# Layer 0's chosen experts in blocks of 128 dispatched rows instead of 256

### Which function is being tuned?

```python
x = hidden_states.reshape(-1, h)                       # 4096 x 256
shared = silu(x @ shared_gate_w.T) * (x @ shared_up_w.T) @ shared_down_w.T
logits = x @ router_weight.T                           # 8 experts
top_v, top_i = top_k(softmax(logits), 2)
cw = ...                                               # the two weights, zero for other experts
gate, up = split(einsum('th,eih->eti', x, gate_up_proj))   # 256 -> 2 x 128
per_expert = einsum('eti,ehi->eth', silu(gate) * up, down_proj)  # 128 -> 256
out = einsum('eth,te->th', per_expert, cw) + sigmoid(x @ shared_expert_gate_w.T) * shared
```

### What does the change do?

The blocks become 71 of 128 rows. Each block's loads, transposes, splits and products are half as large; a row of the block table now stands for 128 rows. There are still six buffers of loaded rows, each half as large, and the load of block s still waits for block s-6 to be scaled. Output buffers are six of 128 rows instead of four of 256. The scaling, before shared by both engines in each block, is done by ScalarE for even blocks and by VectorE for odd ones; VectorE copies the target rows of all. The eight weight pieces are placed every eight blocks instead of every four.

```diff
-BLOCKS = T * K0 // (2 * P) + E0 - 1
+BLOCKS = T * K0 // P + E0 - 1
-            NX, NY0 = 6, 4
+            NX, NY0 = 6, 6
             def x_rows(s):
-                return rows0[:, 2 * (s % NX):2 * (s % NX) + 2, :]
+                return rows0[:, s % NX, :]
+            def y_done(s):
+                return s // 2 + 1, s + 1
+            def wait_written(eng, s):
+                on_act, on_dve = y_done(s)
+                eng.wait_ge(y_act, YA + on_act)
+                eng.wait_ge(y_dve, YD + on_dve)
...
                     for s in range(BLOCKS):
                         if s >= NX:
-                            sp.wait_ge(y_act, YA + s - NX + 1)
-                            sp.wait_ge(y_dve, YD + s - NX + 1)
+                            wait_written(sp, s - NX)
                         row = sp.value_load(rowtab[0:1, s:s + 1], min_val=0, max_val=PAD0)
-                        sp.dma_start(x_rows(s), slots0_d[bass.ds(row, 2 * P), :].rearrange("(b p) w -> p b w", p=P))\
+                        sp.dma_start(x_rows(s), slots0_d[bass.ds(row, P), :])\
                           .then_inc(in_x[s % NX], 16)
...
                     def block_out(s):
-                        act.wait_ge(down_mm, U0 + s + 1)
-                        want(act, moved[s % NY0], sent_before(s))
-                        act.activation(y_rows(s, 0), bank[:, 2 + s % 2, 0:D], ACT.Copy, scale=x_rows(s)[:, 0, D + 1:D + 2])\
-                           .then_inc(y_act, 1)
+                        if s % 2 == 0:
+                            act.wait_ge(down_mm, U0 + s + 1)
+                            want(act, scattered[s % NY0], sent_before(s))
+                            act.activation(y_rows(s), bank[:, 2 + s % 2, 0:D], ACT.Copy, scale=x_rows(s)[:, D + 1:D + 2])\
+                               .then_inc(y_act, 1)
...
                     def block_out(s):
-                        want(dve, moved[s % NY0], sent_before(s))
-                        dve.tensor_copy(tgt0[:, s % NY0, :], x_rows(s)[:, :, D:D + 1].bitcast(I32).rearrange("p b a -> p (b a)"))
-                        dve.wait_ge(y_act, YA + s + 1)
-                        dve.tensor_scalar(y_rows(s, 1), bank[:, 2 + s % 2, D:2 * D], x_rows(s)[:, 1, D + 1:D + 2], None, ALU.mult)\
-                           .then_inc(y_dve, 1)
+                        want(dve, scattered[s % NY0], sent_before(s))
+                        target = dve.tensor_copy(tgt0[:, s % NY0:s % NY0 + 1], x_rows(s)[:, D:D + 1].bitcast(I32))
+                        if s % 2:
+                            dve.wait_ge(down_mm, U0 + s + 1)
+                            target = dve.tensor_scalar(y_rows(s), bank[:, 2 + s % 2, 0:D], x_rows(s)[:, D + 1:D + 2], None, ALU.mult)
+                        target.then_inc(y_dve, 1)
...
                     def block_rows(s):
                         pe.wait_ge(in_x[s % NX], XIN + 16 * (s // NX + 1))
                         want(pe, ln_xT, XT + s - 1 if s > 1 else 0)
-                        for b in range(2):
-                            for k in range(KD):
-                                last = pe.transpose(bank[:, s % 2, (k * 2 + b) * P:(k * 2 + b + 1) * P],
-                                                    x_rows(s)[:, b, k * P:(k + 1) * P], ident[:])
+                        for k in range(KD):
+                            last = pe.transpose(bank[:, s % 2, k * P:(k + 1) * P], x_rows(s)[:, k * P:(k + 1) * P], ident[:])
                         last.then_inc(ln_T, 1)
```

More of the change, by code:

```diff
@@ L623, in build @@
             outrow0 = sb("outrow0", [P, TILES * K0], I32, at=two)
-            tgt0 = sb("targets0", [P, NY0, 2], I32, at=two)
+            tgt0 = sb("targets0", [P, NY0], I32, at=two)
             lg = sb("logits", [P, 2, CT, R0], at=two)
@@ L646, in build @@
             slotk0 = sb("slotk0", [P, CT * K0], at=two)
-            thr = sb("thresholds", [1, T // (2 * P)], at=two)
+            thr = sb("thresholds", [1, T // P], at=two)
             blk = sb("block_numbers", [1, BLOCKS], at=two)
             cnt = sb("counts", [1, E0], at=two)
-            over = sb("over_threshold", [1, E0, T // (2 * P)], at=two)
+            over = sb("over_threshold", [1, E0, T // P], at=two)
             nblk = sb("expert_blocks", [1, E0], at=two)
@@ L694, in build @@
             y_dve, YD = s_out, CHUNKS
+            scattered = [*moved, *y0_in]
             in_x, in_e = x_in[0:NX], x_in[NX:NX + 2]
@@ L699, in build @@
             XT, XHI, LNT = 2 * (QB + CHUNKS), 2 * CHUNKS, QB + CHUNKS
-            moved_to = [16 * CT * K0 * len(range(i, CHUNKS, 3)) for i in range(3)] + [0]
+            moved_to = [16 * CT * K0 * len(range(i, CHUNKS, 3)) for i in range(3)] + [0] * 3
             def unit_cols(u):
@@ L708, in x_rows, with y_rows @@
             def x_rows(s):
-                return rows0[:, 2 * (s % NX):2 * (s % NX) + 2, :]
-            def y_rows(s, b):
-                return rows0[:, 2 * NX + 2 * (s % NY0) + b, 0:D]
+                return rows0[:, s % NX, :]
+            def y_rows(s):
+                return rows0[:, NX + s % NY0, 0:D]
+            def y_done(s):
[4 more added lines that the diff above has]
+                eng.wait_ge(y_dve, YD + on_dve)
             def dmas(q):
@@ L740, in sent_before @@
             def sent_before(s):
-                return moved_to[s % NY0] + 32 * (s // NY0)
+                return moved_to[s % NY0] + 16 * (s // NY0)
             with nc.Block() as block:
@@ L805, in _ @@
                         if s >= NX:
-                            sp.wait_ge(y_act, YA + s - NX + 1)
-                            sp.wait_ge(y_dve, YD + s - NX + 1)
+                            wait_written(sp, s - NX)
                         row = sp.value_load(rowtab[0:1, s:s + 1], min_val=0, max_val=PAD0)
-                        sp.dma_start(x_rows(s), slots0_d[bass.ds(row, 2 * P), :].rearrange("(b p) w -> p b w", p=P))\
+                        sp.dma_start(x_rows(s), slots0_d[bass.ds(row, P), :])\
                           .then_inc(in_x[s % NX], 16)
-                        if s % 4 == 1 and 2 * CHUNKS + s // 4 < PIECES:
-                            load_part(2 * CHUNKS + s // 4)
+                        if s % 8 == 1 and 2 * CHUNKS + s // 8 < PIECES:
+                            load_part(2 * CHUNKS + s // 8)
                     for par in range(2):
@@ L839, in _ @@
                     ln_rstd_job(pool, QB, 0)
-                    pool.iota(thr[:], pattern=[[2 * P, T // (2 * P)]], base=0, channel_multiplier=0,
+                    pool.iota(thr[:], pattern=[[P, T // P]], base=0, channel_multiplier=0,
                               allow_small_or_imprecise_dtypes=True).then_inc(consts0, 1)
@@ L877, in _ @@
                     for s in range(BLOCKS):
-                        pool.wait_ge(y_act, YA + s + 1)
-                        pool.wait_ge(y_dve, YD + s + 1)
-                        for b in range(2):
[L881 to L884, removed]
+                        wait_written(pool, s)
+                        pool.indirect_dma_start(
+                            y0_d, bass.IndirectOffsetOnAxis(ap=tgt0[:, s % NY0:s % NY0 + 1], axis=0),
+                            y_rows(s), None, bounds_check=T * K0 - 1, oob_is_err=False)\
+                            .then_inc(scattered[s % NY0], 16)
                     for i in range(NY0):
-                        pool.wait_ge(moved[i], moved_to[i] + 32 * len(range(i, BLOCKS, NY0)))
+                        pool.wait_ge(scattered[i], moved_to[i] + 16 * len(range(i, BLOCKS, NY0)))
                 @block.scalar
@@ L957, in block_rows @@
                         want(act, gate_mm, U0 + s - 1)
-                        act.activation(x_hi[:, s % 2, :, 0:2 * P], bank[:, s % 2, :].rearrange("p (k t) -> p k t", k=KD), ACT.Copy)\
+                        act.activation(x_hi[:, s % 2, :, 0:P], bank[:, s % 2, 0:D].rearrange("p (k t) -> p k t", k=KD), ACT.Copy)\
                            .then_inc(x_hi_ready, 1)
@@ L963, in block_silu @@
                         act.wait_ge(prod_ready, U0 + s - 1)
-                        act.activation(sg[:, s % 2, 0:2 * P].rearrange("p (b n) -> p b n", b=2),
-                                       bank[:, 4 + s % 2, :].rearrange("p (b n) -> p b n", b=2)[:, :, 0:P], ACT.Silu)\
+                        act.activation(sg[:, s % 2, 0:P], bank[:, 4 + s % 2, 0:P], ACT.Silu)\
                            .then_inc(sg_ready, 1)
@@ L970, in block_hidden @@
                         act.wait_ge(down_mm, U0 + s - 1)
-                        act.activation(act_hi[:, s % 2, 0:2 * P], bank[:, 6 + s % 2, 0:2 * P], ACT.Copy).then_inc(hi_ready, 1)
+                        act.activation(act_hi[:, s % 2, 0:P], bank[:, 6 + s % 2, 0:P], ACT.Copy).then_inc(hi_ready, 1)
                     def block_out(s):
-                        act.wait_ge(down_mm, U0 + s + 1)
-                        want(act, moved[s % NY0], sent_before(s))
```

(55 more changed lines are left out.)

### Where does the old version spend its time?

One profiled execution on the slowest core, in us unless ns is written; L12 is line 12 of the kernel. 1 busy time (PEld: TensorE's weight loads), 2 busy tenths in 40 slices (PEclk: granted clock), 3 DMA queues, 4 the chain that ended last, 5 costly groups with the idle time before them and its releaser, 6 DMA issues. The chain is left out here.

```text
span 1201.8 us, 19226 instructions
## 1 busy us (share of the span) xinstructions
PE 953.7 (79%) x5657; PEld 806.4 (67%) x5657; DVE 645.2 (54%) x2295; ACT 470.2 (39%) x1745; POOL 533.4 (44%) x588
## 2 busy tenths in 40 slices
PE   4779983899899964999737999999999995599810
PEld 3446741778787754888727888888888884587600
DVE  1420033566676652666536788888888874143300
ACT  1344242232222232556424656656666571222200
POOL 0210002245545451666623665445455444267881
PEclk9888795788888896999958999999999996799955
DMA  9354435277868666878487872441330300499867
GB/s 303 118 166 109 133 85 150 53 177 211 202 196 228 179 185 201 261 238 247 129 231 128 206 191 75 142 148 52 113 104 27 104 15 14 135 290 258 155 72 145
DMA packets 156663, 185.54 MB, mean 154 GB/s; under 512 B 15907, under 2 KB 136889, under 8 KB 156562
## 3 DMA queue, kind: packets, MB, share of 16 engines
q1 hardware_dynamic: 87186, 101.80, 29.6%
q0 software_dynamic: 30656, 46.46, 17.8%
q10 hardware_dynamic: 38720, 36.07, 10.0%
HBM read 96.19 MB, written 103.63 MB: 166 GB/s over the span
## 5 line engine op out<-in xcount | busy, mean ns | idle before, releaser
L1619 ACT ACTIVATE att<-bank,mx 128x77 f32<-128x77 f32 x512 | 159.6, 349 | 121.8 <-DVE mx L1683 121.8
L1582 POOL DMA_INDIRECT slots_d<-rows,place x128 | 128.1, 1001 | 76.7 <-DVE place L1771 45.8
L1619 ACT ACTIVATION_READ_ACCUMULATOR att<-bank,mx 128x1 f32 x512 | 118.3, 231 | 0.0
L881 POOL DMA_INDIRECT y_d<-rows,targets x78 | 81.3, 1043 | 66.8 <-DVE rows L1221 45.6
L1843 PE MATMUL bank<-vwo_hi,attT_hi 128*128 128x256 f32 x320 | 93.8, 293 | 0.0
L1844 PE MATMUL bank<-vwo_lo,attT_hi 128*128 128x256 f32 x320 | 90.7, 284 | 0.0
L1845 PE MATMUL bank<-vwo_hi,attT_lo 128*128 128x256 f32 x320 | 90.6, 283 | 0.0
L1698 DVE TENSOR_TENSOR attT_lo<-bank,attT_hi 128x512 fp32r<-128x512 f32 (+2 forms) x128 | 58.5, 479 | 50.4 <-ACT attT_hi L1609 35.9
L1843 PE MATMUL bank<-wqk_hi,xa_hi 128*128 128x462 f32 (+1 forms) x192 | 72.2, 376 | 7.4 <-DVE xa_lo L1688 5.2
L1243 PE MATMUL bank<-wd_hi,act_hi 128*128 128x256 f32 (+1 forms) x206 | 69.8, 339 | 4.7 <-POOL act_lo L849 4.6
L855 POOL DMA_INDIRECT slots_d<-rows,place x64 | 65.8, 1028 | 15.3 <-issue 15.3
(11 more groups left out here) (302 smaller groups left out, 2838.3 us busy)
## 6 DMA issues: line engine op xcount, KB each, us to landing
expert_gate_up<-in_wgu SPq DMA_DIRECT2D x40, 256.0 KB, 4.2
rows<-slots_d SPq DMA_DIRECT2D x39, 260.0 KB, 3.3
slots_d<-zrow SPq DMA_DIRECT2D x8, 1168.0 KB, 11.6
expert_rows<-slots_d SPq DMA_DIRECT2D x32, 292.0 KB, 3.9
x_res<-y_d POOLq DMA_DIRECT2D x14, 512.0 KB, 10.1
expert_down<-in_wd SPq DMA_DIRECT2D x40, 128.0 KB, 4.7
wqk_d<-wqk ACTq DMA_DIRECT2D x32, 154.0 KB, 3.1
vwo_d<-vwo ACTq DMA_DIRECT2D x16, 308.0 KB
```

The costliest lines, as they stand in the source:

```text
L881: pool.indirect_dma_start(y0_d, bass.IndirectOffsetOnAxis(ap=tgt0[:, s % NY0, b:b + 1], axis=0), y_rows(s, b), None, bounds_check=T * K0 - ...
L1582: pool.indirect_dma_start(slots_d, bass.IndirectOffsetOnAxis(ap=place[:, 1 - par, k:k + 1], axis=0), rows[:, 1 - par, :], None, bounds_che ...
L1619: last = act.activation(att[:, par, h * S:(h + 1) * S], bank[:, a, i * S:(i + 1) * S], ACT.Exp, scale=-1.0, bias=mx[:, par, h:h + 1], accu ...
```

### How fast was the old version?

| | before |
|---|---|
| median of 3 runs | 1210.15 us |
| profiled execution | 1203.82 us, span 1201.8 us |
| PE busy | 953.7 us (79%) |
| VectorE busy | 645.2 us (54%) |
| ScalarE busy | 470.2 us (39%) |
| GpSimd busy | 533.4 us (44%) |
| row loads of the stage | 39, 260.0 KB each, median 3.3 us to landing |
| scatters of the stage | 78, from 478.9 us on, the last begun at 602.0 us |

### Did it help?

The edit cost 3.3% of the run time.

| | before | after |
|---|---|---|
| median | 1210.28 us | 1249.47 us |
| runs | 1201.77 to 1223.64, 10 runs | 1243.71 to 1265.75, 10 runs |
| ratio | | 1.0334, 95% interval 1.0297 to 1.0371 |
| profiled span | 1201.8 us | 1247.9 us |

What follows compares the result with a forecast made beforehand. The loop of load, products and scaling was to bind the block stage: 5.75 us per three steps, 1.92 a block, taken as about 2.0. 71 blocks in 142 us, 23 us more, plus about 1 us for the table, gave 1233 us, range 1208 to 1255.

Steps and rivals of the forecast that it cites:

- Slower because loads don't shrink with the step: Block stage: a load waits until block s-3 is scaled and is mostly latency; 0.50 for slower by over 2%.
- a load landed just in time at 256 rows: Block stage before: rows transposed about 3.5 us after the load's issue, where a load takes 2.6 to 5.3 us.
- The load was put at 2.7 us: Buffer loop after the change: a load of half the bytes takes 2.7 us, most of it latency.
- The step of about 2.0 us and the stage of 142 us: Block stage: 1.92 us a block, about 2.0 with load scatter and clock; 71 blocks take 142 us, 23 us more.
- The predicted loop: Three steps of the block stage: products 1.25, release and scaling 0.7, issue 0.8, transposes 0.3, load 2.7; 5.75 us.
- the 0.80 us taken for the issue of a load: Buffer loop: from scaling's end at 541.23 to the load's issue at 542.03; entered as 0.8 us.
- That TensorE's work alone would let a block take 1.4 to 1.5 us: Block stage: by TensorE's work alone a half-size block takes about 1.4 to 1.5 us, 71 of them 99 to 107 us.
- The strongest way to the other side: Block stage: loads land in under 1.6 us, about 1.5 us a block, kernel about 1199 us; no chance of its own.
- The clock: Block stage: may fall when TensorE idles a quarter of the time; with load scatter, lifts 1.92 to about 2.0 us.
- The block table: Block table: its longer operations add about 1 us.

### Why the prediction came out right, and which of its steps were wrong

- **The main cause.** Halving the blocks halves the work of a block but leaves two costs of each block whole, and there are 71 blocks instead of 39. One is the loop through the six buffers of loaded rows: a load can't start before the block six earlier is scaled. With twelve buffers the kernel took 1223.75 us instead of 1249.47, and the excess over the kernel before fell from 39.2 to 16.8 us, by 22.4 us. The other is on TensorE's own queue: each block's expert is read from a table into a register, and the addresses of its weights are worked out from it, with 0.8 us from the start of the read to the first gate product. With constants in place of both (so that the routed experts use other weights) the kernel with twelve buffers went from 1223.75 to 1192.22 us, by 31.5 us. The same replacement in the kernel before took it from 1206.39 to 1199.79 us, by 6.6 us.
- **How far the split holds.** The three differences, 22.4 and 31.5 us less the 14.2 us by which the kernel with twelve buffers and constants stood below the kernel before, come to 39.7 us for the 39.2 us measured. They have to, being steps from one kernel to the next, so that sum is no evidence. And the two costs overlap: with six buffers and the read moved ahead of the wait for rows, the matmuls' waits for rows rose from 15.4 to 34.9 us and the kernel still took 1246.65 us. So 31.5 us is what the read and its address instructions cost once loads are in time. What they cost with six buffers wasn't measured, nor what the read and the address instructions cost each. Smaller blocks did save something: with constants in both, 128 rows and twelve buffers took 7.6 us less than 256 rows and six.
- **Slower because loads don't shrink with the step: right, but half of the story.** The prediction read from the timeline that a load landed just in time at 256 rows, and said that it would be late at 128. Waits for rows grew from 4.2 to 15.4 us on the matmuls and from 5.7 to 20.5 us on the weight loads, and vanished with twelve buffers, where 16.8 us over the kernel before were left that this step doesn't explain. The load was put at 2.7 us; the median was 2.3 us (3.3 us for twice the bytes before). By the Trainium skill, SBUF — State Buffer, "The DMA setup-cost knee", a transfer pays some 2 us that don't scale with its bytes. The traces agree: half the bytes took the shortest load from 2.6 to 2.0 us only.
- **The step of about 2.0 us and the stage of 142 us: too short.** The 71 blocks took 2.38 us each on average (166.3 us over 70 steps between the copies), and the stage 166.3 us. The predicted loop had terms for products, scaling, issue, load and transposes, and none for the read of the expert, 0.8 us between the transposes and the gate product. So the forecast of 1233 us stood 16 us under the 1249.47 us measured. That the range of 1208 to 1255 us held it owes something to luck, since the range wasn't drawn for a second cost. The sum did hold such a read without naming it: of the 0.80 us taken for the issue of a load, most passes from the start of SyncE's read of the block's row from a table, at 541.3 us and 0.26 us long, to the issue at 542.03. The same kind of read on TensorE's queue was left at nothing.
- **That TensorE's work alone would let a block take 1.4 to 1.5 us: right for the array, wrong for its queue.** The array needs 1.39 us, as the kernel with constants shows. But with the read an undisturbed step takes 1.84 us. It is read here as about 1.0 us from the first gate product to the next read, in which the queue is given its twelve matmuls and the address instructions, and 0.8 us for the read, during which nothing new is given to the array. At 256 rows the same 0.8 us stand beside twice as many matmuls. There the read starts at 541.5 us, 1.7 us ahead of the gate product at 543.19 that needs it, while earlier products still run, and the undisturbed step is 2.79 us with the read and 2.79 us without it. That is why the cost could not be seen as idle time in most steps of the kernel before. By the Trainium skill, Perfetto Trace Analysis, "Sequencer Loop", engine instructions are pushed into a queue while control instructions are executed by the sequencer itself; the trace agrees, with 0.30 us for the table read and 0.15 us for the register operations behind it, and an array that ran empty.
- **The strongest way to the other side, loads that no longer bind, at 1199 us: wrong as stated.** Its condition, a load landing in under 1.6 us, was never met: the quickest took 2.0 us. And with twelve buffers, where the loads did not bind, the kernel took 1223.75 us, since the read stayed. Only with both out did it fall below the kernel before.
- **The clock.** It was said that the clock may fall when TensorE idles. It did around the longest wait for rows, 3.10 us, which ended at 531.97 us: the window of 530 to 537 us shows a granted clock of 0.54, close to the lower of its two levels (1.2 of 2.4 GHz), where the stretch of 500 to 530 us shows 1.00. Over the whole stage it was 0.92, and with twelve buffers 1.00. Its share of the 22 us was not measured by itself.
- **The block table** was to add about 1 us. The first copy of target rows starts 0.8 us later (478.1 for 477.3 us), but in the kernel with six buffers and the early read, whose table is the same, it starts at 482.6 us: a term of this size can't be told from such shifts.

### What carries over to other kernels?

Before work is cut into smaller pieces, list what each piece costs regardless of its size, and not only on the engines: a register read on an engine's own queue doesn't count as busy time in the profile, and in this case it was hidden at 2.79 us of matmuls a block and exposed at 1.39 us. Add the queue's own time (here 0.8 us for the read and about 1.0 us for the rest) and compare it with the array's work per piece. For a prefetch, count the time from the release of a buffer to its next use in steps of the new length; a ring of as many, but smaller, buffers covers less time.

### What did the runs show of the hardware?

- The read of one table entry into a register of TensorE's queue took 0.30 us (median) and up to 1.50 us; with its register operations some 0.8 us passed before the first product that needs it. Six address instructions a block, of 32 to 46 ns each, came with it. Moving the read ahead of the wait for rows saved nothing that could be measured: with twelve buffers the gap moved with it (18.9 us ahead of the row transposes), with six the matmuls waited 34.9 us for rows instead of 15.4.
- A releaser in the list of waits can be a name only. With the read in front of the gate product, 16.6 us of its waits were put down to VectorE's product; with the read elsewhere 0.4 us.
- A few long waits remain open: with six buffers single loads took up to 5.3 us and some steps about 6 us; with twelve a load still took up to 5.0 us, but none was waited for within the stage. No run here separated those from the clock that fell behind them.
